# Reordering SyncE's DMA issues at the start of two attention stages, and moving three small pieces of a scan stage

**Trace summary.** How to read it: one execution, slowest core, us unless ns; L and a number is a source line. 1 busy time by engine, 2 the same in 40 slices (tenths; PEclk the granted TensorE clock), 3 DMA queues, 4 the chain that set the end, 5 groups by cost and what they waited for, 6 DMA issues and landing times.

```text
span 3010.0 us, 50573 instructions
## 1 busy us (share of the span) xinstructions
PE 2627.4 (87%) x20154; PEld 1423.8 (47%) x20154; DVE 1899.6 (63%) x2978; ACT 1468.0 (49%) x2612; POOL 1157.9 (38%) x1072
## 2 busy tenths in 40 slices
PE   7899999897787866999888898988779999999787
PEld 5666666642232322788544454444433333333243
DVE  4343434439999999565266656657556666666477
ACT  4352535226666753354162544626226666566355
POOL 0555455517777875000244435261233433331000
PEclk9999999898898988999999999999879999999889
DMA  3323141412313230333334223334065545441301
GB/s 96 92 56 102 51 106 58 103 58 91 133 36 112 78 106 21 152 141 111 100 114 134 92 87 97 113 99 164 15 143 128 116 105 122 106 100 46 128 29 43
DMA packets 196766, 284.50 MB, mean 95 GB/s; under 512 B 84388, under 2 KB 86468, under 8 KB 195636
## 3 DMA queue, kind: packets, MB, share of 16 engines
q1 hardware_dynamic: 196532, 281.27, 31.9%
HBM read 192.08 MB, written 63.31 MB: 85 GB/s over the span
## 4 chain that ended last, share of the span: by engine, by line
PE 42%; DVE 10%; issue 4%; ACT 4%; POOL 2%; DMA 1%; SPq 1%; DVEq 0%; ACTq 0%; POOLq 0%
PE ps L236 9%; PE ps L3648 4%; PE ps L3661 4%; PE ps L2085 4%; PE ps L2096 4%; PE ps L3580 3%; PE ps L3597 2%; PE ps L3631 2%; PE ps L2751 1%; PE ps L3585 1%; DVE arena L3014 1%; DVE arena L3012 1%; PE ps L2759 1%; ACT cross L3741 1%; DMA arena<-arena 1%
## 5 line engine op out<-in xcount | busy, mean ns | idle before, releaser
L236 PE MATMUL ps<-arena 128*128 128x512 f32 (+3 forms) x1264 | 460.9, 517 | 13.2 <-ACT arena L2851 6.1
L3833 DVE TENSOR_REDUCE cross<-ps 128x1 f32<-128x512 f32 x512 | 327.6, 685 | 172.6 <-PE ps L3631 172.6
L3741 ACT ACTIVATE cross<-ps 128x512 f32<-128x512 f32 x512 | 276.6, 592 | 147.8 <-PE ps L3648 147.5
L1721 POOL TENSOR_TENSOR arena<-arena 128x1024 f32<-128x1024 f32 x128 | 306.3, 2397 | 103.1 <-DVE arena L1713 102.7
L1737 PE MATMUL ps<-arena 128*128 128x512 f32 x512 | 272.0, 674 | 42.2 <-POOL arena L1721 42.2
L236 PEld LDWEIGHTS ps<-arena 128*128 128x128 f32 (+2 forms) x1264 | 187.0, 153 | 238.0 <-issue 167.8
L1713 DVE TENSOR_TENSOR_SCAN arena<-ps,arena 128x1024 f32<-128x1024 f32 x128 | 291.6, 2279 | 1.2 <-ACT ps L1704 1.1
L1704 ACT ACTIVATE ps<-arena 128x511 f32<-128x511 f32 x256 | 165.3, 679 | 152.8 <-DVE arena L1713 152.3
L609 POOL TENSOR_TENSOR arena<-arena 128x31 f32<-128x31 f32 (+15 forms) x217 | 138.9, 640 | 194.4 <-DMA arena<-d_a 177.9
L1737 PEld LDWEIGHTS ps<-arena 128*128 128x128 f32 x512 | 106.6, 217 | 200.9 <-issue 124.0
L2515 POOL TENSOR_TENSOR arena<-arena 128x512 f32<-128x512 f32 x64 | 66.8, 1044 | 285.8 <-DVE arena L3167 285.8
(11 more groups left out here) (364 smaller groups left out, 5160.3 us busy)
## 6 DMA issues: line engine op xcount, KB each, us to landing
arena<-d_bc SPq DMA_DIRECT2D x32, 1024.0 KB, 5.4
cross<-d_parts SPq DMA_DIRECT2D x192, 128.0 KB, 4.5
arena<-d_x SPq DMA_DIRECT2D x16, 1024.0 KB, 5.3
d_parts<-cross SPq DMA_DIRECT2D x32, 512.0 KB, 3.2
d_x<-arena SPq DMA_DIRECT2D x48, 256.0 KB, 2.5
arena<-in_D_wlm SPq DMA_DIRECT2D x12, 1024.0 KB, 6.2
d_signs<-arena SPq DMA_DIRECT2D x32, 256.0 KB, 2.1
arena<-arena SPq DMA_DIRECT2D x64, 128.0 KB, 2.1
```

What stands on the lines that cost most here:

```text
L236: ins = pe.e.matmul(ps[:m, :n], lhsT(k), rhs(k), start=(k == 0), stop=(k == chunks - 1))
L1721: pool.e.tensor_tensor(h, h, s.bc[turn % s.SLOTS][:, 1], ALU.mult).then_inc(*pool.up("scan_hC"))
L3741: act.e.activation(s.E[:, k % 2, j], s.rexp.bank((u, i)), ACT.Exp).then_inc(*s.rexp.empty(act, (u, i)))
L3833: dve.e.tensor_reduce(s.mx[:, u % 2, t, h:h + 1], s.rmax.bank((u, m)), AX.X, ALU.max, negate=True).then_inc(*s.rmax.empty(dve, (u, m)))
```

**Starting point.**

- median of 3 runs: 3011.58 us (3009.14 to 3011.75)
- the profiled execution: 3011.75 us, span 3010.0 us
- PE busy in the span: 2627.4 us (87%)
- DVE busy: 1899.6 us (63%)
- ACT / POOL busy: 1468.0 us (49%) / 1157.9 us (38%)
- DMA: 284.50 MB, mean 95 GB/s
- scan, stretch 850 to 1000 us: DVE busy 149.48 of 150.00 us, ACT 95.61, POOL 119.53
- cross, first exponential: 2241.1 us; the stage's exponentials end near 2805 us

**Task.**

```python
x = _layernorm(x + _L0_attn_ref(x, ...))                 # delta rule
x = _layernorm(x + _L0_xattn_ref(ctx_1024, x, ...))      # "scan": selective state space scan, gated by x
x = _layernorm(x + _L0_ffn_ref(x, ...))                  # sign FFN
x = _layernorm(x + _L1_attn_ref(x, ...))                 # "landmark": block-local and global attention, RoPE
x = _layernorm(x + _L1_xattn_ref(x, ctx_1024, ...))      # "cross": 32-head cross-attention, axial RoPE
x = _layernorm(x + _L1_ffn_ref(x, ...))                  # quantised FFN

# scan, per batch
def step(state, inp):
    d, b, c, u = inp
    dA = jnp.exp(d[..., None] * A)
    state = state * dA + (d * u)[..., None] * b[:, None, :]
    return (state, jnp.einsum('bdn,bn->bd', state, c))

# cross
q = apply_axial_rope((x @ Wq).reshape(b, n, 32, 16), pos_map)
k = apply_axial_rope(k, ctx_pos_map)
w = jax.nn.softmax(jnp.einsum('bqhd,bkhd->bhqk', q, k) * scale, axis=-1)
attn = jnp.einsum('bhqk,bkhd->bqhd', w, v)
```

**Modification.** Scan: the next batch's projection of chunk 0 on TensorE goes from item 7 to item 4, and the steps of the softplus of chunk 3 (and the logarithms of 2 and 3) one or two items earlier. Landmark: the load of batch 1 of x (1 MB) is issued at local step -2 and not at step 1, so ahead of the swaps of chunks 5, 6 and 7. Cross: the two swaps of unit 1 come ahead of the unfolding of unit 0; the loads of the output weight and bias (`sp_late`) come right behind that unfolding and not at the end of the prologue; the first half of unit 0's maxima rows is issued after the queries of unit 2 are unfolded, and not after `sp_keep(1, 1)`; the second half is issued in the main loop, behind the load of batch 1.

```diff
-    PE_IN = {7: (0, None), 8: (1, 0), 9: (1, 1), 10: (2, 0), 11: (2, 1), 12: (3, 0), 13: (3, 1)}
+    PE_IN = {4: (0, None), 8: (1, 0), 9: (1, 1), 10: (2, 0), 11: (2, 1), 12: (3, 0), 13: (3, 1)}
...
-    OWN_SOFT = {"raw": {0: [2], 4: [3]}, "abs": {2: [2], 6: [3]}, "ln": {9: [2, 3]}, "floor": {3: [2], 7: [3]},
-                "log": {10: [2], 11: [3]}, "dt": {11: [2], 12: [3]}}
+    OWN_SOFT = {"raw": {0: [2], 2: [3]}, "abs": {2: [2], 4: [3]}, "ln": {8: [2, 3]}, "floor": {3: [2], 5: [3]},
+                "log": {9: [2], 10: [3]}, "dt": {10: [2], 11: [3]}}
...
-            if phase == "local" and k == 1 and b == 0:
+            if phase == "local" and k == -2 and b == 0:
                 sp.e.wait_ge(*s.ring.at_filled(sp, ("xT", 0, T - 1)))
                 s.sp_x(sp, 1)
...
         s.sp_keep(sp, 0, 1)
         s.sp_keep(sp, 0, 0)
+        for w in range(2):
+            s.sp_swap(sp, 1, w)
         for w in (1, 0):
             s.sp_unfold(sp, 0, w)
-        for w in range(2):
-            s.sp_swap(sp, 1, w)
+        s.sp_late(sp)
         for f in range(1, s.AHEAD):
             for w in range(2):
                 if f + 1 < s.AHEAD:
                     s.sp_swap(sp, f + 1, w)
-                s.sp_keep(sp, f, w)
-                if (f, w) == (1, 1):
+                s.sp_stack(sp, f, w)
+                if f + 1 == s.AHEAD and w == 0:
                     s.sp_rows(sp, 0, 0)
-                if (f, w) == (s.AHEAD - 1, 1):
-                    s.sp_rows(sp, 0, 1)
-                s.sp_unfold(sp, f, w)
-        s.sp_late(sp)
         for i in range(s.UNITS + 1):
             f, nb = i + s.AHEAD, i // C + 1
             if i % C == 0 and nb < B:
                 s.sp_x(sp, nb)
-            if i and s.unit(i) is not None:
+            if s.unit(i) is not None:
                 s.sp_rows(sp, i, 1)
```

**Forecast.** The prediction took GpSimd's chain behind the swap of chunk 5 to bound landmark, TensorE the cross stage after its late start, and VectorE the scan. Its terms, 4.5 + 7 + 0.5 = +12 us, gave 3023.5 us, range 3013 to 3031 us.

**Effect.** The kernel now needs 0.62% more time.

The changed kernel took 3031.45 us (median, 3025.77 to 3038.11; eleven executions in all went from 3016.23 to 3038.11) against 3011.01 us before. The ratio is 1.0062, 95% interval 1.0037 to 1.0088, that is about +19 us (11 to 26 us). The profiled execution of the changed kernel took 3033.01 us, with a span of 3031.2 us. The table sets the two traces side by side; each length is the difference of two starts that the traces give.

What follows compares the result with a forecast made beforehand.

Steps and rivals of the forecast that it cites:

- 11.5 us: Landmark and cross stages: +4.5 us for the later swap of chunk 5 and +7 us for the later cross start.
- VectorE is busy 149.48 of 150 us and its work is unchanged: Scan stage: VectorE is full and its work stays the same, so perhaps +0.5 us in all.
- its 0.5 us: Scan stage: the logarithm now follows the gate's activation by one item, perhaps +0.5 us in all.
- +7 us: Cross stage: first maxima rows issued near 2244 us, landing near 2248 us, so its start is +7 us in all and stays.
- two more trips to DRAM and back: Cross stage: first maxima rows wait behind two more keeps, 3.7 us each, and three unfoldings, about 2.7 us of issue.
- unit 1's rotation come some 9 us earlier: Cross stage: GpSimd's rotation of unit 1 starts some 9 us earlier, which pays part of the late start.
- 2 to 3 us from the two swaps put ahead of the first unfolding: Cross stage: two swaps, 512 KB, go ahead of unit 0's unfolding, which the first scores wait for: +2 to 3 us.
- The late weights: Cross stage: 1.25 MB of late weights, 7.1 us, stand ahead of unit 1's parts.
- nothing gives it back: Landmark stage: GpSimd works without a gap after the swap of chunk 5, so its 4.5 us delay stays whole.

**Why the direction was right and the size came from elsewhere.**

The kernel was forecast 12 us slower, at 3023.5 us within 3013 to 3031 us; it measured 3031.45 us, ratio 1.0062, so slower as forecast, at the upper edge of the range (the median is 0.45 us above it) and by about half as much again. The direction was argued from the two stages where SyncE's order changed; the main cause lies in the third. That the time still came so near the range is luck: those two stages were given 11.5 us, and their edits alone gave +0.14% and +0.09%, some 7 us together, neither of which can be told from nothing.

**The main cause is the scan stage: 13.5 of the 21.2 us between the two traces.** The prediction put +0.5 us on it, from "VectorE is busy 149.48 of 150 us and its work is unchanged". This is the step that failed. The stretch that it read, 850 to 1000 us, is not the one where most was lost, which is the first 80 us of the stage, from 688.9 us on; over the whole stage VectorE stood idle 7.3 us before and 20.5 us after. An engine that is 99.7% busy has no gap to fill, so a change can only take from it, and what has to be checked is how much slack the engines that feed it have at the item where work is put. Two moves took it; the first was measured by itself, and the second on top of the first:

- The softplus of chunk 3 on ScalarE, from item 6 to item 4. ScalarE reached it before its inputs were there: in the first batch it waited 4.69 us for GpSimd's step sizes of chunk 1, in the second 3.96 us for TensorE's projection of chunk 3. With its own 3 us on top, the next decays came late, and VectorE's scans stood idle 3.48, 1.89, 1.55 and 1.23 us in the four batches. With the table of the softplus alone the stage took 509.8 us in place of 501.9 us, and the kernel about 6 us more (ratio 1.0021). With that block one item later, and all else of the table new, the scans' waits for ScalarE fell from 8.3 to 0.9 us and the stage to 503.3 us. An unchanged scan took 501.7 to 503.6 us over four traces, so nothing was left of the loss, and the earlier logarithms, on which the prediction had put its 0.5 us, cost nothing that shows. It is the place of ScalarE's wait that counts, and not its length: in the kernel before, ScalarE's blocks of this kind waited 17.0 us in all and after it 15.9 us (11.2 us for TensorE's projections, 4.7 us for GpSimd), but before the change the decays were far enough ahead. The dependence stands in the code: at item 4 ScalarE asks for what GpSimd makes only after its weighing of item 4, that is after VectorE's scan of item 4.
- The projection of the next batch on TensorE, from item 7 to item 4. When this move was added to the first one, VectorE's waits for the sums rose from 2.6 to 7.2 us and the stage by 6.1 us. Why it costs is shown only in part. The projection needs the bank that this softplus reads, so in the first batch TensorE stood 7.08 us, with the sums behind it. But at the first sums of chunk 1 it was level again, 43.9 us into the stage with the old place and with the new one. There it waited 0.47 us for VectorE with the softplus table alone, and 3.28 us in the changed kernel, where the granted clock fell to 0.55 and the six matmuls behind the pause took 5.28 us in place of 2.68 us (4.38 us with the scan changes alone). The rounds of convolution and sums that follow take TensorE 5.15 us for each 3.3 us item of VectorE, so the lost time could not be made good, and VectorE's waits for the sums in this batch were 5.4 us (4.2 us with the scan changes alone) in place of 2.6 us. Part of this is the clock and not the change: the four traces with the scan of before pause 2.7 us at the same place; in one, the kernel before, the clock stayed at 1.00, and in three it fell (the six matmuls took 4.2 to 4.4 us, the waits for the sums over the stage were 3.5 to 4.4 us and not 1.7 us). What the move costs in the later batches was not taken apart.

**The cross stage: right in kind, about right in size, wrong in part of the reason.** The forecast was +7 us, through maxima rows that wait behind two more trips to DRAM and back. The two further trips are in the chain (6.04 and 5.92 us in place of the 3.7 us each that it counted), behind one that also stood there before and now took 9.92 us. The rows were issued 60.8 us behind the stage's first projection, 12.8 us later than before, where the forecast had some 13 us; TensorE stood 8.9 us waiting for them, and the first exponential came 8.7 us later. The forecast also had unit 1's rotation come some 9 us earlier, and its first part did go out 29.1 us into the stage in place of 39.2 us. By the last exponential 4.4 us were left between the two traces, but that is at different clocks (0.97 before, 0.98 after). Three traces with the old order and a clock of 0.98 took 617.6 to 618.0 us from the first projection to the last exponential, and the kernel after 625.8 us, so that at the same clock about 8 us stay, close to the 7 us that the forecast let stay. With the rows issued one trip earlier the first exponential was back in place (58.2 us, before 58.3 us), which shows that the order of the rows is what held it. The prediction also expected 2 to 3 us from the two swaps put ahead of the first unfolding; in the changed kernel's trace the first maximum comes 34.8 us behind the first projection and before 34.6 us, so that term was nil there, and 1.8 us in the run of the cross stage alone. The late weights do stand in the queue ahead of the first trip of 9.92 us; what that alone costs was not measured. The Trainium skill (DMA: Bandwidth & Descriptors, Queues, rings and completion order) has descriptors of one ring consumed in order on each DMA engine. The trace agrees, with 9.92 us for that trip behind the two loads and the unfoldings against 6.04 us for the next, but shared bandwidth would look the same.

**Landmark: the mechanism was seen, its price was not.** The forecast was that the swap of chunk 5 lands 4.5 us later behind the 1 MB load, and that nothing gives it back. It landed 8.04 us after its issue in place of 5.71 us, so 2.3 us later and not 4.5 us, and GpSimd, which came to it earlier, waited 9.61 us for it in place of 5.00 us. From there on "nothing gives it back" was an assumption: from the stage's first score product to its end it took 699.3 us, before 698.7 us, and eight traces of this stage lie between 697.0 and 702.2 us, six of them without the edit. With this edit alone the kernel took 3012.2 us against 3009.4 us, ratio 1.0009 (0.9993 to 1.0025).

**The sum.** The scan changes alone gave +0.42%, the cross change alone +0.14%, the landmark edit alone +0.09%: +0.65% together, where the whole change gave +0.62%. The last two can't each be told from nothing. How much of the cross stage's late start reaches the end of the kernel is open: the stage's main part went from 555.6 to 570.5 us over the traces with the granted clock, 0.99 to 0.96, which is more than what is sought. In the two traces with the late start the clock was 0.98 and 0.99, and in five without it 0.96 to 0.98; whether the 9 us pause bought anything was not tried.

**What to carry to other kernels.**

Where one engine is busy all the time, its busy share says that nothing is gained there, not that nothing can be lost: for each piece that moves in an in-order stream, ask what it waits for at its new place, and what stands behind it. A feeder that is only 64% busy still stalls the full engine if it is made to wait at the wrong item; here one item decided over 6 us. A piece moved forward can also leave its engine waiting later on, and behind that pause TensorE may run at a lower clock just where it is needed most (0.55 here). And the order in which one queue issues transfers is a list of waits: a small transfer that the next phase needs should not stand behind round trips whose inputs come later.

**What was not expected of the hardware.**

The granted clock of TensorE moved by itself between executions of the same code. Over the main part of the cross stage, five traces with the same order there had 0.96 to 0.98, and 570.5 to 559.6 us with it. In the scan stage the same pause of 2.7 us left the clock at 1.00 in one trace, while in three others it was 0.72 to 0.85 over the two stretches of 4 us from the end of the pause on. Thirty repeats of the kernel before spread over 22.6 us, as wide as the effect of the whole change, while the first three had agreed within 2.6 us. Effects under 0.2% had to be read from the stage's own length and waits.
